# A transformer stack with a mixture of experts: the shared expert inside the routing, the second norm's scaling behind the feed-forward, a new order of calls

## The edit

The second norm of a layer is no longer applied ahead of the transposes. The unscaled x goes in, with its standard deviation (GpSimd's power of +0.5) as the last row, which multiplies the bias; relu commutes with the positive factor. VectorE takes the reciprocal behind the low part, and `move` multiplies the feed-forward's output by it, in one instruction for each half:

```diff
-    base = np.eye(P)
-    base[P - 1, :] = -1
+    base = np.eye(P, k=-1)
+    base[0, :] = -1
...
+                    if n % 2 == 0:
+                        pool.tensor_tensor(b.xe[i % 2][:, :, X_STD], b.ms[:, :], half[:, :], ALU.pow).then_inc(b.s_rstd.sem, 1)
+                        return
...
+                if n % 2 == 1:
+                    dve.reciprocal(b.rstd[:, :], b.xe[i % 2][:, :, X_STD]).then_inc(b.s_att.sem, 1)
...
-                dve.tensor_tensor(x(b, i), b.ps[:, 0, 0:T].rearrange("p (t f) -> p t f", f=D), x(b, i), ALU.add)\
-                    .then_inc(b.s_moved.sem, 1)
+                if n % 2 == 1:
+                    dve.tensor_tensor(x(b, i), b.ps[:, 0, 0:T].rearrange("p (t f) -> p t f", f=D), x(b, i), ALU.add)\
+                        .then_inc(b.s_moved.sem, 1)
+                    return
+                dve.wait_ge(b.s_att.sem, b.s_att.value(i, 2 * n))
+                for t in range(TILES):
+                    last = dve.scalar_tensor_tensor(x(b, i)[:, t, :], b.ps[:, 0, t * P:(t + 1) * P],
+                                                    b.rstd[:, t:t + 1], x(b, i)[:, t, :],
+                                                    ALU.mult, ALU.add)
+                last.then_inc(b.s_moved.sem, 1)
...
             def transposes(b, i, n):
-                norm, src = (n + 1, b.xn) if n < 2 * LAYERS else (LAST, b.z)
-                pe.wait_ge(b.s_normed.sem, b.s_normed.value(i, norm))
+                if n % 2 == 1:
+                    src = b.xe[i % 2][:, :, 2:2 + D]
+                    pe.wait_ge(b.s_rstd.sem, b.s_rstd.value(i, n + 1))
+                else:
+                    src = b.xn if n < 2 * LAYERS else b.z
+                    pe.wait_ge(b.s_normed.sem, b.s_normed.value(i, n // 2 + 1))
```

The shared expert (k = 2) takes its place right behind the logits, gate and up in one bank; VectorE's routing is cut in two (`route`, then `weights`) with the shared product between them. The sum starts with the shared chunk and waits for the second pair only at chunk 2:

```diff
-EXPERT_PS = ("logits", "gate0", "up0", "coefT", "spread0", "gate1", "up1", "spread1", "gate2", "up2", "down")
+EXPERT_PS = ("logits", "gate2", "up2", "gate0", "up0", "coefT", "spread0", "gate1", "up1", "spread1", "down")
...
             def down(b, i):
-                pe.wait_ge(b.s_units.sem, b.s_units.of(EXPERT_UNITS, f"product{PAIRS}", i))
-                for t in range(TILES):
-                    tok = slice(t * P, (t + 1) * P)
-                    for c in range(CH + 1):
+                order = (CH,) + tuple(range(CH))
+                pe.wait_ge(b.s_units.sem, b.s_units.of(EXPERT_UNITS, "product1", i))
+                for c in order:
+                    if c == 2:
+                        pe.wait_ge(b.s_units.sem, b.s_units.of(EXPERT_UNITS, "weighed1", i))
+                    for t in range(TILES):
+                        tok = slice(t * P, (t + 1) * P)
```

The load of W2 (1 MB) leaves GpSimd's queue for SyncE's, behind the weights of layer 1. The lists of calls of all four computing engines are in a new order, through all layers; the start as an example, TensorE's:

```diff
             condition()
             first_rows(A)
+            first_rows(B)
             parameters()
+            first_rows(C)
             bias_rows(0)
-            first_rows(B)
-            first_rows(C)
             first_rows(D_)
+            modulation(0)
             bias_rows(1)
-            modulation(0)
```

More of the change, by code:

```diff
@@ L160, in program @@
         neghalf = sb("neghalf", [P, TILES])
+        half = sb("half", [P, TILES])
         epsilon = sb("epsilon", [P, TILES])
@@ L171, in program @@
             n = "ABCD"[c]
-            b.xe = [sb(f"x{n}{k}", [P, TILES, D + 1]) for k in range(2)]
+            b.xe = [sb(f"x{n}{k}", [P, TILES, XW]) for k in range(2)]
             b.stat = sb("stat" + n, [P, TILES, 6])
@@ L752, in _ @@
             pool.memset(epsilon[:, :], EPS).then_inc(s_const, 1)
+            pool.memset(half[:, :], 0.5).then_inc(s_const, 1)
             pool.memset(unit[:, 0:P - 1], 0.0).then_inc(s_const, 1)
@@ L954, in _ @@
                 shift_out(C, i)
+                rstd(D_, i, 10)
+                if i + 1 < STEPS:
+                    rstd(A, i + 1, 1)
                 rstd(C, i, 10)
@@ L1161, in route @@
             def route(pair, i, part):
-                n = [0 if part == 0 else 3]
+                n = [(0, 3, 8)[part]]
                 def step(op):
@@ L1204, in route, with weights, step, then @@
                 then(lambda b: dve.tensor_reduce(b.rank[:, :, :], b.gt[:, :, :, :], AXX, ALU.add))
+            def weights(pair, i):
+                n = [8]
+                def step(op):
+                    for b in pair:
+                        op(b).then_inc(b.s_route.sem, 1)
+                    n[0] += 1
+                def then(op):
+                    k = n[0]
+                    for b in pair:
+                        dve.wait_ge(b.s_route.sem, b.s_route.value(i, k))
+                        op(b).then_inc(b.s_route.sem, 1)
+                    n[0] += 1
                 for b in pair:
@@ L1268, in _ @@
             first_rows(D_)
+            in_scale(D_, 0)
             scale(A, 0, 1)
-            in_scale(C, 0)
-            in_scale(D_, 0)
             in_enter(D_, 0)
             low(0)
+            in_scale(C, 0)
             low_part(A, 0, 0)
             modulation(1)
+            modulation(2)
             scale(B, 0, 1)
-            in_enter(C, 0)
-            positive_keys(A, 0, 0)
-            low_part(B, 0, 0)
-            modulation(2)
-            positive_queries(A, 0, 0)
-            masked(A, 0, 0)
+            positive_keys(A, 0, 0)
+            positive_queries(A, 0, 0)
+            low_part(B, 0, 0)
+            bias_plus_one(1, LAYERS)
+            masked(A, 0, 0)
+            in_enter(C, 0)
+            positive_keys(B, 0, 0)
             divided(A, 0, 0)
-            positive_keys(B, 0, 0)
             positive_queries(B, 0, 0)
@@ L1287, in _ @@
             low(1)
-            scale(D_, 0, 1)
             divided(B, 0, 0)
             modulation(3)
-            low(2)
+            modulation(4)
             move(A, 0, 1)
             move(B, 0, 1)
-            modulation(4)
+            low(2)
+            scale(D_, 0, 1)
             scale(C, 0, 1)
-            scale(B, 0, 2)
-            low(3)
-            scale(A, 0, 2)
             for i in range(STEPS):
                 low_part(D_, i, 0)
+                if i == 0:
+                    low(3)
                 low_part(C, i, 0)
@@ L1308, in _ @@
                 divided(C, i, 0)
+                move(A, i, 2)
                 positive_queries(D_, i, 0)
                 masked(D_, i, 0)
-                move(A, i, 2)
                 move(C, i, 1)
@@ L1442, in _ @@
                 scale(C, i, 7)
-                scale(A, i, 8)
                 move(D_, i, 6)
                 low_part(C, i, 6)
+                move(B, i, 7)
                 low_part(A, i, 7)
-                move(B, i, 7)
                 scale(D_, i, 7)
@@ L1481, in _ @@
                 route(AB, i, 1)
+                gate_up(A, i, 2)
                 move(D_, i, 8)
+                gate_up(B, i, 2)
+                weights(AB, i)
+                gate_up(B, i, 0)
                 gate_up(A, i, 0)
-                gate_up(B, i, 0)
+                leave(D_, i)
                 move(C, i, 8)
-                leave(D_, i)
+                stats(D_, i)
                 weigh(B, i, 0)
                 weigh(A, i, 0)
-                stats(D_, i)
+                leave(C, i)
                 gate_up(B, i, 1)
+                stats(C, i)
                 weigh(B, i, 1)
+                scale_last(D_, i)
                 gate_up(A, i, 1)
-                scale_last(D_, i)
+                finish(B, i, 0)
                 weigh(A, i, 1)
-                gate_up(B, i, 2)
-                leave(C, i)
-                stats(C, i)
-                gate_up(A, i, 2)
                 scale_last(C, i)
-                finish(B, i, 0)
+                low_part(D_, i, 8)
                 if i + 1 < STEPS:
@@ L1511, in _ @@
                 low_part(C, i, 8)
+                route(CD, i, 0)
+                route(CD, i, 1)
+                if i + 1 < STEPS:
+                    positive_keys(B, i + 1, 0)
+                gate_up(D_, i, 2)
                 if i + 1 < STEPS:
                     low_part(A, i + 1, 0)
-                route(CD, i, 0)
-                route(CD, i, 1)
+                gate_up(C, i, 2)
+                weights(CD, i)
                 gate_up(D_, i, 0)
-                if i + 1 < STEPS:
-                    positive_keys(B, i + 1, 0)
                 gate_up(C, i, 0)
@@ L1686, in out_project2, with high_then_low @@
                 last.then_inc(b.s_outps.sem, 1)
-            def expand(b, i, l, k):
-                pe.wait_ge(b.s_x_lo.sem, b.s_x_lo.value(i, 2 * l + 2))
-                if i == 0:
-                    pe.wait_ge(s_low, 2 * l + 2)
-                for c in (2 * k, 2 * k + 1):
-                    last = exact(b, b.ps[:, k, c % 2 * T:(c % 2 + 1) * T], w1_hi[:, l, c * P:(c + 1) * P],
-                                 w1_lo[:, l, c * P:(c + 1) * P])
-                last.then_inc(b.s_w1ps.sem, 1)
+            def high_then_low(b, parts, low):
+                for n, (o, w_hi, w_lo) in enumerate(parts):
+                    mm(o, w_hi, b.x_hi[:, :], start=n == 0, stop=False)
```

(77 more changed lines are left out.)

474 lines of the change are left out of this document (227 added, 247 removed).

## What the kernel has to compute

```
def _encoder_layer(x, ...):
    h = _layernorm(x, ln1_s, ln1_b)
    q, k, v = h @ Wq + bq, h @ Wk + bk, h @ Wv + bv
    x = x + (_linear_attention(q, k, v) @ Wo + bo)
    h = _layernorm(x, ln2_s, ln2_b)
    return x + relu(h @ W1 + b1) @ W2 + b2          # 128 -> 512 -> 128

def ffn(x):                                          # after the four layers
    shared_out = (silu(x @ shared_gate) * (x @ shared_up)) @ shared_down
    probs = softmax(x @ router)                      # 8 experts, top 2 kept
    expert_out[e] = (silu(x @ gate[e]) * (x @ up[e])) @ down[e]
    return sum_e coef[e] * expert_out[e] + shared_out
```

## Baseline

| | before |
|---|---|
| median of the runs | 609.63 us |
| the profiled execution's own time | 609.01 us |
| its span in the profile | 607.1 us |
| TensorE matmul busy | 574.8 us, 95% |
| VectorE busy | 438.4 us, 72% |
| ScalarE busy | 394.8 us, 65% |
| GpSimd busy | 269.3 us, 44% |
| granted TensorE clock, mean | 0.997 |

### Profiler output for the unedited kernel

How to read it: one execution, slowest core, us unless ns; L and a number is a source line. 1 busy time by engine, 2 the same in 40 slices (tenths; PEclk the granted TensorE clock), 3 DMA queues, 4 the chain that set the end, 5 groups by cost and what they waited for, 6 DMA issues and landing times.

```text
span 607.1 us, 13106 instructions
## 1 busy us (share of the span) xinstructions
PE 574.8 (95%) x4578; PEld 539.1 (89%) x4578; DVE 438.4 (72%) x1412; ACT 394.8 (65%) x1392; POOL 269.3 (44%) x431
## 2 busy tenths in 40 slices
PE   4889999999899999999999999999999999999977
PEld 3577899998899999998999999997899999998977
DVE  5856577677885777777896777777987665667774
ACT  4667676886575666677585666677675666566641
POOL 5343466664403436654404345646324334446310
PEclk9999999999999999999999999999999999999999
DMA  8500240040000000000000000000000000000000
GB/s 250 172 4 1 80 161 1 23 153 1 20 1 18 2 2 1 2 2 1 2 17 21 0 2 2 2 1 1 1 18 19 2 2 2 1 2 1 2 18 17
DMA packets 10785, 15.58 MB, mean 26 GB/s; under 512 B 969, under 2 KB 8221, under 8 KB 10337
## 3 DMA queue, kind: packets, MB, share of 16 engines
q1 hardware_dynamic: 8368, 11.47, 6.0%
q0 software_dynamic: 720, 2.30, 1.4%
q10 hardware_dynamic: 1632, 0.98, 0.5%
HBM read 12.61 MB, written 2.14 MB: 24 GB/s over the span
## 4 chain that ended last, share of the span: by engine, by line
PE 86%; DVE 5%; POOL 2%; ACT 2%; issue 2%; DMA 1%; SPq 1%; DVEq 0%; POOLq 0%
PE psD L1558 20%; PE psB L1558 19%; PE psA L1558 19%; PE psC L1558 19%; PE psD L1626 1%; PE psB L1626 1%; PE psA L1626 1%; PE psC L1626 1%; DMA wm<-in_wmod 1%; PE psB L1677 1%; PE psC L1677 1%; PE psA L1677 1%; DVE guC L1227 1%; POOL rstdB L817 1%; DVE guD L1101 1%
## 5 line engine op out<-in xcount | busy, mean ns | idle before, releaser
L817 POOL TENSOR_TENSOR rstdD<-msD,neghalf 128x2 f32<-128x2 f32 x36 | 26.2, 727 | 64.1 <-ACT ziD L452 46.8
L817 POOL TENSOR_TENSOR rstdC<-msC,neghalf 128x2 f32<-128x2 f32 x36 | 25.1, 699 | 50.7 <-ACT eqkC L452 50.5
L817 POOL TENSOR_TENSOR rstdA<-msA,neghalf 128x2 f32<-128x2 f32 x36 | 25.6, 712 | 49.3 <-ACT eqkA L452 48.2
L817 POOL TENSOR_TENSOR rstdB<-msB,neghalf 128x2 f32<-128x2 f32 x36 | 25.8, 717 | 36.4 <-ACT eqkB L452 32.6
L452 ACT ACTIVATE eqkA<-xA 128x129 f32<-128x129 f32 x64 | 19.2, 303 | 24.2 <-DVE xA L1148 24.2
L1558 PE MATMUL psC<-w,H 128*128 128x128 f32 x256 | 31.3, 276 | 0.9 <-ACT H L475 0.9
L1558 PE MATMUL psB<-w,H 128*128 128x128 f32 x256 | 31.5, 276 | 0.0
L1558 PE MATMUL psD<-w,H 128*128 128x128 f32 x256 | 31.4, 276 | 0.0
L1558 PE MATMUL psA<-w,H 128*128 128x128 f32 x256 | 31.2, 275 | 0.0
L1558 PEld LDWEIGHTS psC<-w,H 128*128 128x128 f32 x256 | 29.9, 192 | 1.2 <-ACT H L475 1.2
L1558 PEld LDWEIGHTS psB<-w,H 128*128 128x128 f32 x256 | 29.8, 192 | 0.5 <-issue 0.5
(11 more groups left out here) (556 smaller groups left out, 2402.5 us busy)
## 6 DMA issues: line engine op xcount, KB each, us to landing
M<-modulation_rows SPq DMA_DIRECT2D x2, 1280.0 KB, 8.4
M<-modulation_rows SPq DMA_DIRECT2D x1, 2560.0 KB, 8.7
out<-X SPq DMA_DIRECT2D x16, 128.0 KB, 1.9
w<-in_attn_W POOLq DMA_DIRECT2D x1, 1024.0 KB, 8.5
M<-in_attn_W SPq DMA_DIRECT2D x3, 256.0 KB, 4.5
X<-in_attn_x_in ACTq DMA_DIRECT2D x2, 256.0 KB, 3.5
M<-in_attn_W ACTq DMA_DIRECT2D x1, 256.0 KB, 3.6
wo<-in_attn_Wo POOLq DMA_DIRECT2D x1, 256.0 KB, 3.6
```

What stands on the lines that cost most here:

```text
L817: pool.tensor_tensor(b.rstd[:, :], b.ms[:, :], neghalf[:, :], ALU.pow).then_inc(b.s_rstd.sem, 1)
```

## Forecast, written ahead of the run

TensorE was taken to bound the kernel. From 609.6 us, 3 for the inner routings, 1.5 for the end and 1.5 for the start were subtracted, giving 603.6 us, range 598.5 to 608.5.

## On the chip

Faster: a run takes 2.7% less time than it did.

The kernel after takes 592.82 us (four runs, 591.95 to 593.74) against 609.67 us before, a ratio of 0.9727 with a 95% interval of 0.9705 to 0.9748: 16.8 us faster, more than the forecast 6 us, and below the range.

A forecast was written before the change was run, and what follows sets the result against it.

The forecast's parts named there:

- TensorE bounds the kernel and is full in the layers: In a stretch of layers, 200 to 270 us, TensorE is busy 69.89 of 70 us, one matmul every 118.6 ns.
- The shared expert's matmuls fill the ranking, 1 us for each inner routing: At three inner routings, a pair's 12 matmuls, issued while VectorE ranks the experts, fill 1.3 us; 1 us expected from each.
- At the end part of the sums goes ahead, 1.5 us: After the last weighing, both sums (4.5 us) open with the shared expert and half the pairs, partly going ahead: 1.5 us.
- The second norm counts nothing: In each second norm, dropped multiplication, added reciprocal and split move give -46 ns on VectorE, beneath a full TensorE: nothing counted.
- The start: the load's place and a better order, 1.5 us: In the first 36 us, W2's later load shortens the 6.91 us weight wait; shorter norm and new order help: 1.5 us together.
- The other side, 612 us by VectorE's added passes at the routing: VectorE's added work costs each routing 0.7 us and the layers' order stalls TensorE once per round: 612 us; slower 0.10.

The follow-up runs named there:

- The experts' part alone: Kernel before plus the shared expert's new place and sum, experts' products with high parts first, and new call order from the fourth layer's end: 611.3 us.
- the norm's part alone: Kernel before with the second norm's scaling only behind the feed-forward, the 64 multiplications ahead of the transposes dropped, other calls in their old order: 610.24 us.
- both parts together: Kernel before with the norm's and experts' changes and the feed-forward's high parts first; opening, W2's load and order inside the layers as before: 607.81 us.

## Looking back

### Why the prediction was right in direction and missed the size

The kernel went from 609.67 to 592.82 us where 603.6 us with 598.5 to 608.5 was forecast. The main cause of the gain is that TensorE, which bounds the kernel and is full in the layers, lost pauses in two places. In the opening and the first round it won 7.7 us, 6.2 of them idle time. In the experts' stage, from the hand-over from the fourth layer to the end, it won 8.7 us over rounds 2 to 4: 2.4 us of idle time and 6.3 us of busy time for the same matmuls. Of those 6.3 us some 1.7 (an estimate) are a fall of its clock in the profiled execution of the kernel before; in the rest the pauses between matmuls are too short to show as idle time. With the new norm, the shared expert's new place, the products that begin with the high parts, and one well-placed scaling of VectorE, but with the opening and the layers' order of before, the kernel took 600.76 us against 609.51, a ratio of 0.9858, and its rounds 2 to 4 were 7.0 us shorter. The experts' part alone took 611.3 us and the norm's part alone 610.24 us, against 608.53 before; neither had the feed-forward's product that begins with the high parts.

Point by point:

- *TensorE bounds the kernel and is full in the layers.* Right: in 70 us of layers it was busy 69.9 us before and 69.6 after, with 590 and 588 matmuls.
- *The shared expert's matmuls fill the ranking, 1 us for each inner routing.* The step failed in its mechanism, though rounds 2 and 3 became 1.9 and 2.6 us shorter. In the inner rounds of the kernel before TensorE had no wait for VectorE's ranking over 0.2 us; its waits of 1.6 and 0.2 us for it stand in the last round alone. What it waited for was the entry to the stage: chain D's last scaling, 3.1 us in four rounds, and chain D's second norm, 1.8 us; in the kernel after these waits are gone, and waits of 2.0 and 1.9 us for the high parts of chains D and C stand there. The prediction had no term for what stands at the entry. There the gain is made or lost: with the experts' part alone TensorE waited 3.4 us in each round, 1.6 for chain A's last scaling and 0.9 each for two low parts; with both parts together but for the place of that one scaling the waits still cost 1.4 us a round, and the time was 607.81 us.
- *At the end part of the sums goes ahead, 1.5 us.* The step failed in its mechanism. The sums of D and C still run as one block behind everything, 4.71 us (2.46 and 2.25) against 4.48. What shortened is the stretch ahead of them, from the coefficients' transposes to the start of the sums: 591.07 to 598.93 us before, 578.18 to 582.32 after, 7.9 us against 4.1. The shared expert's 12 matmuls no longer stand there (1.4 us at 0.12 us each), and the clock of 0.66 between 590 and 595 us in the kernel before cost 1.7 us (0.34 x 5); both are estimates. The wait for the ranking just ahead of the stretch fell from 1.57 to 0.40 us. The last round became 4.3 us shorter.
- *The second norm counts nothing.* Right alone: 610.24 us, and VectorE's time for a norm went from 841 to 844 ns (the forecast's -46 ns took chain D's 442 ns for all four chains and for the move; the others took 420, and the move 421). As a statement on the whole change it is open. With the old norm put back into the new order the kernel took 626.18 us, but the places of the 64 multiplications in that order were chosen by hand and 43 of all 128 of their kind met a GpSimd operation that made them longer; the new order's other steps with the old norm at well-chosen places were not measured.
- *The start: the load's place and a better order, 1.5 us.* This term was mis-sized most: the first round ended 7.7 us earlier; 4.2 of them were there by 60 us, where chain A's second attention division began at 55.20 us instead of 59.39. The second part of the modulation weights landed 2.8 us after its issue instead of 6.9. The load of W2 alone is worth 0.5 to 1.6 us in the old order. In the new order it is a condition: with the load put back, the kernel took 598.93 us. In the profiled one of its runs, the slowest at 600.18 us, TensorE waited 3.94 us for the modulation weights and then had 0.61 of its clock for 15 us; its fastest run, at a mean clock of 0.997, took 596.55 us.
- *A step that the prediction gave no term:* in the feed-forward's first product the high parts of both chunks run before the wait for the low part. With this alone undone the kernel took 600.41 us, a ratio of 0.9861 where the full change has 0.9727: 8 us by the ratios, 6.3 us between the profiles, some 2 us in each of rounds 2 to 4. Of these 1.3 us lie in the layers, which take 80.16 us in round 3 without the step, 78.86 with it and 78.66 before: in the layers the step only pays for what the rest of the change costs there. The prediction read the profile's rows by engine and did not ask which matmul may start on which operand.
- *The other side, 612 us by VectorE's added passes at the routing,* did not come; VectorE's busy time fell from 438.4 to 432.6 us.

So the sum took parts one by one and added them, where they turned out to depend on each other.

That VectorE's in-order queue decides at the entry is shown by swapping two neighbouring calls: 607.81 us (0.9986) became 600.76 us (0.9858), and between the two profiles the layers of rounds 2 to 4 keep their lengths while the time falls at the entry. The Trainium skill, "TensorE: Matmul & The Clock Gate", in its table of specifications, says that VectorE's queue is a strict first-in, first-out one; the trace agrees, a scaling with all operands there began about 1.2 us late behind a move that waited 0.66 us for TensorE.

What stays open: which of the new calls in the opening and the first round win the 6.8 us that separate the kernel with only the opening and the layers' order of before from the kernel after, and whether the new norm is needed beside the other steps. Neither was tried apart.

### What to carry to other kernels

With hand-ordered queues, judge a change by the waits at the seam where it begins: an operation saved or moved inside a stage pays only if the engine that feeds the bottleneck reaches it in time, and one ready instruction behind one that waits can eat the whole win. Price the parts of a compound change together, since either alone may be slower. Look for won time in the busy share too: pauses shorter than a matmul's record do not show as idle. Where a product is split into high and low parts, let the matmuls that need only the part that is there first go ahead, and keep large early loads away from the one that the first long chain of matmuls needs.

### What the runs showed of the hardware

TensorE's granted clock fell after short waits, and not after every one. With 3.94 us of idle time for a weight load, it was 0.61 over the following 15 us; behind the wait of 1.57 us in the last round of the kernel before, 0.66 over 5 us; with four waits of 1.4 us in one kernel, 0.66 over 5 us behind two of them and 1.00 behind the other two. At 0.66 some 3.4 of the 5 us (2 x 0.34 x 5, an estimate) ran at 1.2 GHz, a loss of 1.7 us. Measured by what came back when the wait of 1.36 us was taken away, it cost 0.9 and 1.1 us in rounds where the clock had held and 2.4 us in one where it had fallen. The Trainium skill, "TensorE: Matmul & The Clock Gate", section "Part 1: The HAM clock gate", says that the throttled state is the default and that activity releases it; the fall behind the idle time agrees. The kernel before lost 1.7 us in this way in the profiled execution; its runs had mean clocks between 0.990 and 1.000, so a part of the spread of all these times is the clock.

VectorE's 128x254 multiplication of two SBUF operands took 0.42 us, and 0.83 us in the mean when it began while GpSimd ran a 128x256 operation (43 of 128 in the kernel with the old norm in the new order). The Trainium skill, "SBUF — State Buffer", section "SBUF: two separate sides", says that such a VectorE instruction shares a read port with a GpSimd instruction that reads SBUF, and that whichever starts first has it for its whole length. The 128x256 cases agree: the one shown began 0.07 us into a GpSimd addition of 0.68 us and took 0.89 us. GpSimd's 128x2 power, at 0.7 us as long as the addition, did not lengthen the 27 multiplications that overlapped it (0.42 us in the mean), so there the measurement decides. The power moves fewer elements and is another operation; which of the two makes the difference is not shown.
